# Normalisations in two halves of token tiles, and heads normalised ahead of the last fold

## The edit

`norm_vector` does sum, statistics and aggregates for tiles 0 and 1, then for tiles 2 and 3; if it is given the semaphore of `y`, it waits for the first half before the first and for the second before the second. PE raises `y` after tiles 1 and 3. The scalings raise `x_ready` after tiles 1 and 3; PE transposes and ACT copies each half by itself, and each half has its own PSUM bank. In f1 the store is two DMAs. In c1 the norm of `delta` is split in the same way up to the aggregates, and the copy of `x_tok` is made before the first wait. In c0, the residual with bias and the normalisation of seven pairs come before DVE takes the last fold; behind it only the eighth pair is normalised. `w` and `bias` change places, so that the first half of `k.sum` doesn't overwrite `w`.

```diff
-def norm_vector(nc, dve, link, k, s, y):
-    link(nc.vector.tensor_tensor(k.sum[:], y, k.res[:], ALU.add))
-    for t in range(TT):
-        last = nc.vector.bn_stats(k.stats[:, t, :], k.sum[:, t, :])
-    link(last)
-    for t in range(TT):
-        last = nc.vector.bn_aggr(k.mv[:, t, :], k.stats[:, t, :])
+def half_tiles(h):
+    return slice(h * TT // 2, (h + 1) * TT // 2)
+
+def norm_vector(nc, dve, link, k, s, y, ready=None):
+    for h in range(2):
+        of = half_tiles(h)
+        if ready is not None:
+            dve.wait_ge(ready, h + 1)
+        link(nc.vector.tensor_tensor(k.sum[:, of, :], y[:, of, :], k.res[:, of, :], ALU.add))
+        for t in range(TT)[of]:
+            last = nc.vector.bn_stats(k.stats[:, t, :], k.sum[:, t, :])
+        link(last)
+        for t in range(TT)[of]:
+            last = nc.vector.bn_aggr(k.mv[:, t, :], k.stats[:, t, :])
     last.then_inc(s["var_ready"], 1)
     dve.wait_ge(s["std_ready"], 1)
     link(nc.vector.reciprocal(k.rstd[:], k.std[:]))
-    for t in range(TT):
-        last = nc.vector.tensor_scalar(k.x_tok[:, t, :], k.sum[:, t, :], k.mv[:, t, 0:1],
-                                       k.rstd[:, t:t + 1], ALU.subtract, ALU.mult)
-    last.then_inc(s["x_ready"], 1)
+    for h in range(2):
+        for t in range(TT)[half_tiles(h)]:
+            last = nc.vector.tensor_scalar(k.x_tok[:, t, :], k.sum[:, t, :], k.mv[:, t, 0:1],
+                                           k.rstd[:, t:t + 1], ALU.subtract, ALU.mult)
+        last.then_inc(s["x_ready"], 1)
...
 def norm_scalar(nc, act, k, s, xT_psum):
-    act.wait_ge(s["xT_psum"], 1)
-    nc.scalar.activation(k.x_T[:], xT_psum, ACT.Copy).then_inc(s["xT_ready"], 1)
+    for h in range(2):
+        act.wait_ge(s["xT_psum"], h + 1)
+        nc.scalar.activation(k.x_T[:, :, h * 2 * TP:(h + 1) * 2 * TP],
+                             xT_psum[:, h, :].rearrange("p (c n) -> p c n", c=C2), ACT.Copy)\
+            .then_inc(s["xT_ready"], 1)
...
 def norm_tensor(nc, pe, k, s, xT_psum):
-    pe.wait_ge(s["x_ready"], 1)
-    transpose_rows(nc, k, xT_psum, k.x_tok).then_inc(s["xT_psum"], 1)
+    for h in range(2):
+        pe.wait_ge(s["x_ready"], h + 1)
+        for c in range(C2):
+            for t in range(TT)[half_tiles(h)]:
+                at = (c * 2 + t % 2) * TP
+                last = nc.tensor.transpose(xT_psum[:, h, at:at + TP], k.x_tok[:, t, c * 128:(c + 1) * 128],
+                                           k.ident[0:TP, 0:TP])
+        last.then_inc(s["xT_psum"], 1)
...
 # a0, c0, a1, c1, PE
-                last.then_inc(s["y"], 1)
+                    if t % 2 == 1:
+                        last.then_inc(s["y"], 1)
...
 # c0, DVE
-                take_fold(PAIRS - 1)
-                dve.wait_ge(s["taken"], place["fold", PAIRS - 1] + 1)
+                def normalise_pairs(first, end):
+                    of = slice(first * TT * 2, end * TT * 2)
+                    heads = (end - first) * TT * 2
+                    dve.wait_ge(s["taken"], place["fold", end - 1] + 1)
+                    link(nc.vector.reciprocal(inv[:, of], flat[:, of, HD]))
+                    link(nc.vector.tensor_tensor(scaled_flat[:, of, :], flat[:, of, 0:HD],
+                                                 bcast(inv[:, of].unsqueeze(2), [TP, heads, HD]), ALU.mult))
+                    return nc.vector.tensor_tensor(ctx_rows...[:, first:end], scaled...[:, first:end],
+                        bcast(k.v_scale...[:, first:end]...), ALU.mult)
                 dve.wait_ge(s["w"], 32)
                 link(nc.vector.tensor_tensor(k.res[:], k.x_tok[:], bcast(bias.unsqueeze(1), [TP, TT, D]),
                                              ALU.add))
+                link(normalise_pairs(0, PAIRS - 1))
+                take_fold(PAIRS - 1)
+                normalise_pairs(PAIRS - 1, PAIRS).then_inc(s["ctx"], 1)
+                norm_vector(nc, dve, link, k, s, y, s["y"])
...
 # c1, DVE
+                link(nc.vector.tensor_copy(k.res[:], k.x_tok[:]))
+                for h in range(2):
+                    of = half_tiles(h)
+                    dve.wait_ge(s["y"], h + 1)
+                    link(nc.vector.tensor_tensor(delta[:, of, :], y[:, of, :], row("bo")[:, of, :], ALU.add))
+                    link(nc.vector.tensor_scalar(delta[:, of, :], delta[:, of, :], rs[:, 0:1], None, ALU.mult))
+                    (statistics and aggregates of the half)
...
-                link(nc.vector.tensor_copy(k.res[:], k.x_tok[:]))
                 norm_vector(nc, dve, link, k, s, delta[:])
...
 # f1, SP
-                sp.wait_ge(s["x_ready"], 1)
-                sp.dma_start(d["out"]..., k.x_tok[:]).then_inc(s["out"], 16)
-                sp.wait_ge(s["out"], 16)
+                for h in range(2):
+                    sp.wait_ge(s["x_ready"], h + 1)
+                    sp.dma_start(d["out"]...[:, half_tiles(h), :],
+                                 k.x_tok[:, half_tiles(h), :]).then_inc(s["out"], 16)
+                sp.wait_ge(s["out"], 32)
```

More of the change, by code:

```diff
@@ L417, in _ @@
                 attention_vector(nc, dve, k, s, add_term, sc)
-                dve.wait_ge(s["y"], 1)
-                norm_vector(nc, dve, link, k, s, y)
+                norm_vector(nc, dve, link, k, s, y, s["y"])
 def load_keys(sp, k, pair, chunk):
@@ L556, in layer0_cross_attention @@
             .rearrange("p (g a n) -> p g a n", g=6, a=2)
-        w = k.sum_all[:, 0:2 * D].rearrange("p (c n) -> p c n", c=C2)
-        bias = k.sum_all[0:TP, 2 * D:3 * D]
+        w = k.sum_all[:, 2 * D:4 * D].rearrange("p (c n) -> p c n", c=C2)
+        bias = k.sum_all[0:TP, 0:D]
         side_w = k.shared_w[:].rearrange("p (i c n) -> p i c n", i=2, c=C2)
@@ L1234, in _ @@
                             cut_maxima(PAIRS - 1, step)
-                take_fold(PAIRS - 1)
-                dve.wait_ge(s["taken"], place["fold", PAIRS - 1] + 1)
                 link = linker(dve, s["tail"])
+                flat = out.rearrange("p g t a e -> p (g t a) e")
+                scaled_flat = scaled.rearrange("p g t a e -> p (g t a) e")
+                def normalise_pairs(first, end):
[5 more added lines that the diff above has]
+                                                 bcast(inv[:, of].unsqueeze(2), [TP, heads, HD]), ALU.mult))
+                    return nc.vector.tensor_tensor(
+                        ctx_rows.rearrange("p t (g n) -> p g t n", g=PAIRS)[:, first:end],
+                        scaled.rearrange("p g t a e -> p g t (a e)")[:, first:end],
+                        bcast(k.v_scale[0:TP, :].rearrange("p (g n) -> p g n", g=PAIRS)[:, first:end].unsqueeze(2),
+                              [TP, end - first, TT, 2 * HD]), ALU.mult)
                 dve.wait_ge(s["w"], 32)
@@ L1876, in _ @@
                 row = lambda name: bcast(rows_of[name][0:TP, :].unsqueeze(1), [TP, TT, D])
[L1877 to L1883, removed]
+                link(nc.vector.tensor_copy(k.res[:], k.x_tok[:]))
[4 more added lines that the diff above has]
+                    link(nc.vector.tensor_scalar(delta[:, of, :], delta[:, of, :], rs[:, 0:1], None, ALU.mult))
+                    for t in range(TT)[of]:
+                        last = nc.vector.bn_stats(k.stats[:, t, :], delta[:, t, :])
+                    link(last)
+                    for t in range(TT)[of]:
+                        last = nc.vector.bn_aggr(k.mv[:, t, :], k.stats[:, t, :])
                 last.then_inc(s["var2"], 1)
@@ L2001, in _ @@
             def _(sp):
-                sp.wait_ge(s["x_ready"], 1)
-                sp.dma_start(d["out"].rearrange("(t p) n -> p t n", p=TP), k.x_tok[:]).then_inc(s["out"], 16)
-                sp.wait_ge(s["out"], 16)
+                for h in range(2):
+                    sp.wait_ge(s["x_ready"], h + 1)
+                    sp.dma_start(d["out"].rearrange("(t p) n -> p t n", p=TP)[:, half_tiles(h), :],
+                                 k.x_tok[:, half_tiles(h), :]).then_inc(s["out"], 16)
+                sp.wait_ge(s["out"], 32)
             @block.gpsimd
```

## The program it belongs to

```python
def _layernorm(x, axis=-1, eps=1e-05):
    m = jnp.mean(x, axis=axis, keepdims=True)
    v = jnp.var(x, axis=axis, keepdims=True)
    return (x - m) / jnp.sqrt(v + eps)

x = _layernorm(x + _L0_attn_ref(x, ...))            # causal, 16 heads of 128
x = _layernorm(x + _L0_xattn_ref(x, ctx_2048, ...)) # all 448 tokens against all 12000 keys, 16 heads of 16,
                                                    # q, k, v and the probabilities rounded to 8 bits
x = _layernorm(x + _L0_ffn_ref(x, ...))             # silu, silu, linear; top 2 of 8 gates
x = _layernorm(x + _L1_attn_ref(x, ...))            # causal with a slope per head
x = _layernorm(x + _L1_xattn_ref(x, ctx_2048, ...)) # per sequence, 1500 keys, masked;
                                                    # its own output is layer-normed with gamma, beta
x = _layernorm(x + _L1_ffn_ref(x, ...))             # 8 experts of 176, top 2, and a shared expert
```

## The kernel as it stood

| | |
|---|---|
| runs, us | 1989.98, 1984.67, 1989.99 (median 1989.98) |
| the profiled execution, us | 1981.8 |
| its span, us | 1980.1 |
| busy, share of the span | PE 91%, DVE 68%, ACT 57%, POOL 49% |
| mean granted TensorE clock, share of 2.4 GHz | 0.951 |
| DMA | 132.20 MB, 67 GB/s |

### Profiler output for the unedited kernel

The page is one execution under the profiler, slowest core; times in us unless marked ns, Lnnn a source line. Parts: engine busy times, 40 slices in busy tenths (PEclk is TensorE's granted clock), DMA queues, the critical chain, the costliest instruction groups (busy, mean ns, idle before and its releaser), DMA issues. The chain is left out here.

```text
span 1980.1 us, 38681 instructions
## 1 busy us (share of the span) xinstructions
PE 1809.8 (91%) x15222; PEld 968.5 (49%) x15222; DVE 1349.2 (68%) x2353; ACT 1131.5 (57%) x1657; POOL 970.0 (49%) x1021
## 2 busy tenths in 40 slices
PE   7988999979999999999999999999999578899698
PEld 3476788846665333333333333333333367666454
DVE  1454777775667999999999999999600353676622
ACT  2170556645623777777777777777777253766311
POOL 1010455559702878878787887878878010000000
PEclk9998999979999999999999999999999775999889
DMA  6002444457664111111111011100010240465000
GB/s 220 0 1 55 116 121 120 114 148 173 189 195 122 25 25 21 25 25 21 17 25 25 13 25 25 24 13 1 17 38 28 62 129 1 131 178 166 30 1 10
DMA packets 105395, 132.20 MB, mean 67 GB/s; under 512 B 9047, under 2 KB 94875, under 8 KB 104860
## 3 DMA queue, kind: packets, MB, share of 16 engines
q1 hardware_dynamic: 104364, 128.39, 24.7%
q10 hardware_dynamic: 864, 1.51, 0.2%
HBM read 89.78 MB, written 38.55 MB: 65 GB/s over the span
## 5 line engine op out<-in xcount | busy, mean ns | idle before, releaser
L1127 DVE TENSOR_REDUCE c_top<-c_ps 128x1 f32<-128x500 f32 x1344 | 827.7, 672 | 83.9 <-PE c_ps L875 36.3
L795 POOL TENSOR_SCALAR c_values<-c_values 125x896 f16<-125x896 f32 x768 | 721.5, 939 | 265.3 <-ACT c_values L1343 231.8
L1343 ACT ACTIVATE c_values<-c_ps 125x896 f32<-125x896 f32 x768 | 660.7, 915 | 238.3 <-PE c_ps L952 237.9
L964 PE MATMUL c_ps<-c_values,c_total 125*32 125x448 f32 x3072 | 369.0, 551 | 1.5 <-POOL c_values L795 1.5
L875 PE MATMUL c_ps<-kx,c_qx 64*128 64x500 f16 x1152 | 316.0, 386 | 24.6 <-DVE c_top L1127 15.0
L952 PE MATMUL c_ps<-c_qx,kx 64*125 64x448 f16 x1536 | 252.7, 362 | 4.1 <-ACT c_values L1343 3.9
L875 PEld LDWEIGHTS c_ps<-kx,c_qx 64*128 64x128 f16 x1152 | 82.3, 93 | 289.5 <-DVE c_top L1127 232.7
L815 PE MATMUL c_ps<-shared_w,c_rows 128*125 128x256 f32 x768 | 184.7, 384 | 0.0
L815 PEld LDWEIGHTS c_ps<-shared_w,c_rows 128*125 128x125 f32 x768 | 146.1, 190 | 24.4
L969 PE MATMUL c_ps<-c_values 125*16 125x448 f16 x1536 | 143.8, 352 | 0.0
L2009 POOL MEMSET f_select<- 8x1408 f32 x1 | 1.3, 1262 | 286.5 <-POOLq L1705 286.5
(11 more groups left out here) (275 smaller groups left out, 2158.7 us busy)
## 6 DMA issues: line engine op xcount, KB each, us to landing
c_rows<-in_ctx_T SPq DMA_DIRECT2D x96, 250.0 KB, 3.5
kx<-k_parts SPq DMA_DIRECT2D x192, 93.8 KB, 3.7
v<-c_halves SPq DMA_DIRECT2D x48, 265.6 KB
c_v<-v SPq DMA_DIRECT2D x16, 796.9 KB
k_parts<-c_parts SPq DMA_DIRECT2D x48, 250.0 KB, 2.6
k_T<-c_kback SPq DMA_DIRECT2D x48, 250.0 KB, 5.7
c_kT<-k_T SPq DMA_DIRECT2D x16, 750.0 KB
f_wgu<-in_f_Wgu SPq DMA_DIRECT2D x2, 1408.0 KB, 19.2
```

Of the source, the lines that this page charges most:

```text
L795: nc.gpsimd.tensor_scalar(probs[:, n % SLOTS], expo[:, n % SLOTS], ROUND_AT, 1.0, ALU.add, ALU.mult).then_inc(s["rounded"], 1)
L964: nc.tensor.matmul(ps[32 * g:32 * g + 32, 3, 0:TOKENS], total[:], expo[:, n % SLOTS, g % 2, :], start=(at == 0), stop=False, skip_group_ch ...
L1127: nc.vector.tensor_reduce(top[:, pair % 2, tile, at:at + 1], ring(n)[:, 0:BLOCK], AX.X, ALU.max)\
L1343: nc.scalar.activation(expo[:, n % SLOTS], ps[0:KP, 4 + 2 * (n % 2):6 + 2 * (n % 2), 0:TOKENS], ACT.Exp, scale=UNSCALE, bias=LN255).then_i ...
```

## A guess before measuring

Most of the kernel was taken as PE-paced and untouched; six sublayer ends, where one engine works and the rest wait, were to save 13.7 us in all: 1987.3 (middle of four runs) - 13.7 = 1973.6, range 1964 to 1982.

## Measured

The kernel now needs 0.58% less time.

The changed kernel takes 1976.45 us (median of 5 runs, 1972.13 to 1979.41), the kernel before, timed beside it, 1989.98 (5 runs, 1984.67 to 1990.11): a ratio of 0.9942, 95% interval 0.9922 to 0.9962. Two later comparisons, on two chips, gave 0.9951 (0.9934 to 0.9969) and 0.9953 (0.9938 to 0.9969). Over 49 runs of before, timed beside after or its variants, and 17 of after, the medians are 1986.27 and 1976.45. So the change is worth about 9.8 us; the 13.5 of the first comparison owes something to chance, as its runs of before were long ones. The forecast was 1973.6 with a gain of 13.7.

The account below looks back on a forecast made before the run.

Parts of the forecast that it names:

- c0's heads: c0, last fold's copy to heads' end: 4.67 to 1.20 us, 3.47 saved; 2.3 lost to held POOL, net 1.2.
- Halves under the products: a0, c0, a1: first half's sum and statistics hidden under PE's products, 1.36 us saved each; c1's first norm 1.66.
- rival 2: a0, c0, a1, c1: the halves don't overlap with PE's products, only 6.7 us saved, 1980.6; chance 0.08.
- In sequence: f0, c1's second norm, f1: no product to hide under, so the halves run one after another, +0.32 us each.
- Scalings, transposes and copies: a0, c0, f0, a1, c1: first scaling to `x_T` in halves, 4.15 to 3.12 us, 1.03 saved at each end.
- rival 1: c0's end: POOL isn't held (2.3 us more) and the clock stays up (1.2 more), 17.2 saved, 1970.1; chance 0.12.
- L751's row: At 194 us: POOL instruction taking 2.08 us, median 1.157, beside DVE's two-input L1108; used to price POOL's hold in c0.
- The clock at c0's end: c0's end: with PE idle about 1.25 us, not 4.70, the clock may stay at 2.4 GHz; 1.2 us gained.
- f1's store: f1: the store as two DMAs, the second half issued when the whole was, lands sooner; 0.6 us saved.
- Loops that nothing edits: a1's attention and the loops of c0 and c1: taken as unchanged, 0 us; a1's clock luck put at several us.
- Rival 3: c0's loop falls into a slower rhythm, 0.03 us a rounding costing 23 us, 1996.6; chance 0.03.

## Afterwards

### Why the prediction was right, and where its terms were off

The mechanisms of the halves and of c0's heads were right, that of the clock was not, and the time lay in the range: 1976.45 against 1973.6 (1964 to 1982). The gain was smaller than worked out, 9.8 against 13.7; that and a starting point 1.0 too high (1987.3 against 1986.27) make up the 2.9.

- *Halves under the products*: 1.75 us predicted from the last product's sum to the root; 1.79 to 1.80 in a0, c0 and a1, and 2.29 to 2.32 in c1 (2.25), where in one profile of three the cover was 0.2 short. With `y` whole it is 3.44, and 4.48 in c1, so rival 2 is out. In sequence +0.33 (0.32).
- *Scalings, transposes and copies*: 3.12 predicted, 3.12 measured in c0, and 2.62 in a0, where the transposes ran faster.
- *c0's heads*: 1.20 predicted behind the last fold, 1.19 measured. POOL is held, so rival 1's first half is out. The price was put too high: 2.98 against 2.29 in sum, as three roundings lost 0.72 to 0.85 each where L751's row had given 0.95 to 1.08, and net 1.64 against 2.3, so that this edit alone gave 3.48 - 1.64 = 1.8 us, not 1.2. The Trainium skill ("SBUF — State Buffer", section "Who interferes with whom") has the second to issue blocked for as long as the first runs; worked out from the durations of the three products that gave 2.7. The exclusion is confirmed, also for an instruction with one input, and a product that starts during a rounding is stretched in its turn (1.70 us for 1.09). But the loss was 0.6 of 2.7: a rounding is held only for what is left of the product when it starts (0.86 to 0.99 us), and the two overlap in part (1.74 us for a pair, against 2.1 in strict turns), so the block is not full here.
- *The clock at c0's end*: the mis-sized term. The prediction took +1.2 from PE's shorter idle time behind the last fold. What is left of c0's end when the other terms as measured (1.8 for the heads, 1.32 for the halves, 1.03 for scalings and copies, 4.2 in all) are taken off before's mean of 36.95 is -2.1, 0.0 and +1.7 in after's three profiles, -0.1 in the mean. Shortening one pause was not enough for the products: they take 5.37 to 6.52 us in after and 5.24 to 6.41 in before. It was for the transposes of the heads, in two of after's profiles (0.99 us, where before always has 1.75). Among the last roundings PE still pauses for 0.4 to 0.9 us, five times in after's first profile and twice in before's, as held roundings come late; then it waits for the fold's copy, DVE and ACT. In after's first profile the clock fell at 1536.9, ahead of the last fold, which then took 1.71 us; in before it fell at 1542.7, behind the fold. Filling the longer ones gave the clock back, and more than the upper bound of 2.4: 36.95 - 29.40 - 4.2 = 3.4.
- *f1's store*: from the end of `x_tok` to the span's end 3.03 us in after against 3.63: 0.6 as forecast. The two DMAs in after, KB each and us to landing:

```profile
out<-x_tok SPq DMA_DIRECT2D x2, 224.0 KB, 2.5
```

- *Loops that nothing edits*: taken as unchanged. Rival 3 is out: c0's loop up to the last side value is 0.8 us shorter, not longer. But the prediction had read a1's attention as luck of the clock alone and set it at the middle of the runs; in after all three profiles show its longest form, and c1's loop more time at half clock too; the two take 4.7 us more. That is where most of the missing gain went. Why the granted clock falls earlier there in after is not settled: the instructions of a1's attention are the same, and before itself shows it in 75.4 and in 78.7 us.

### What to carry to other kernels

At the end of a stage where one engine works and the rest wait, let the consumer start on the part of the result that is ready, if the producer's rest takes longer than the consumer's part; in c1 it just did in two profiles and fell 0.2 us short in a third. Work moved under another engine's loop is free only if it shares nothing with that engine, or if that engine isn't the one that ends last: here the two-input VectorE products belonged behind POOL's last instruction, not beside it. And a stage's end can have a clock of its own: price its products by rows from there, and try filling all of its longer pauses, where shortening one may not be enough.

### What the runs showed of the hardware

- A POOL rounding (one SBUF input) is held by a DVE product with two SBUF inputs: 0.94 us becomes 1.66 to 1.79, once for each product, and the product itself goes from 1.09 to as much as 1.70. With one after another the price was 0.72 us each, and a pair took 1.74 us where the two alone take 2.1 with their gaps.
- Spare PE products of 0.1 us in the pauses of 0.9 to 1.4 us, and in that of 3.1 behind the last products, kept the granted clock at 1.00 for 18 us (1534 to 1552), and through all of c0's end in both profiles that have them, where each of the twelve profiles without them has a fall to half in c0's end, and shortened that end by 3.5 us against after's mean (32.90 to 29.40) and by 3.0 where the long products stand behind the last rounding (30.75, the mean of two, to 27.76).
- The same instructions of a1's attention take 75.4, 78.7 or 79.2 us, at a granted clock of 0.68, 0.63 and 0.61; the busy times of DVE, ACT and POOL in them agree to 0.2 us. The mean clock of a run goes with much of its time: before's runs at 0.951 or more are among its shortest (1981.7 to 1985.9), those at 0.945 take 1988.8 to 1991.7.
